# A top-2 expert layer taken in two halves of the tokens, with less of its slot table zeroed

**Profile.** How to read it: one execution, slowest core, us unless ns; L and a number is a source line. 1 busy time by engine, 2 the same in 40 slices (tenths; PEclk the granted TensorE clock), 3 DMA queues, 4 the chain that set the end, 5 groups by cost and what they waited for, 6 DMA issues and landing times.

```text
span 1295.0 us, 18213 instructions
## 1 busy us (share of the span) xinstructions
PE 1005.1 (78%) x6398; PEld 499.3 (39%) x6398; DVE 783.3 (60%) x1540; ACT 624.2 (48%) x1235; POOL 380.7 (29%) x575
## 2 busy tenths in 40 slices
PE   6699799999675917547999999887999997305881
PEld 2366444444553615422333333763222223303550
DVE  6866876675431000398888882578888883912445
ACT  5565356666221403233777776722777775201330
POOL 7437500000154412340000001331111113673553
PEclk9699889999787968866999999986999999557996
DMA  5900333323412099133333110023333213011113
GB/s 148 188 8 1 126 123 134 135 83 83 130 37 56 27 180 136 56 90 122 113 100 117 64 54 2 1 68 109 120 117 103 72 39 98 5 52 48 53 54 101
DMA packets 107954, 108.55 MB, mean 84 GB/s; under 512 B 12476, under 2 KB 89206, under 8 KB 107783
## 3 DMA queue, kind: packets, MB, share of 16 engines
q1 hardware_dynamic: 79417, 87.81, 22.7%
q10 hardware_dynamic: 22240, 11.62, 6.2%
q0 software_dynamic: 6208, 7.96, 2.2%
HBM read 66.26 MB, written 45.08 MB: 86 GB/s over the span
## 4 chain that ended last, share of the span: by engine, by line
PE 60%; DVE 17%; issue 6%; POOL 6%; ACT 5%; DMA 4%; ACTq 3%; SPq 0%; POOLq 0%; DVEq 0%
PE PS L788 13%; PE PS L772 13%; PE PS L745 8%; DVE negm L1453 5%; PE PS L594 4%; PE PS L1009 4%; PE PS L599 3%; ACTq L1188 3%; PE PS L896 3%; PE PS L890 2%; DVE X L1308 2%; PE PS L775 2%; PE PS L748 2%; POOL slots L2065 2%; DVE bn L1297 1%
## 5 line engine op out<-in xcount | busy, mean ns | idle before, releaser
L1453 DVE TENSOR_REDUCE negm<-PS 128x2 f32<-128x1024 f32 (+3 forms) x384 | 406.4, 1087 | 96.6 <-PE PS L745 52.2
L1130 ACT ACTIVATE arena<-PS 128x512 f32<-128x512 f32 (+3 forms) x768 | 364.9, 549 | 176.8 <-PE PS L775 115.7
L772 PE MATMUL PS<-arena 128*128 128x512 bf16 (+3 forms) x768 | 234.6, 363 | 6.6 <-ACT arena L1130 5.3
L788 PE MATMUL PS<-arena,VPAD 128*32 128x512 f32 (+3 forms) x1536 | 185.2, 553 | 0.1
L745 PE MATMUL PS<-arena 32*128 32x512 bf16 (+3 forms) x768 | 143.5, 375 | 30.6 <-DVE negm L1453 27.7
L2093 POOL CAST nmp<-negm 128x16 bf16<-128x16 f32 x48 | 9.2, 193 | 400.5 <-DVE negm L1453 261.3
L745 PEld LDWEIGHTS PS<-arena 32*128 32x128 bf16 x768 | 36.2, 91 | 219.5 <-DVE negm L1453 123.7
L772 PEld LDWEIGHTS PS<-arena 128*128 128x128 bf16 x768 | 68.5, 98 | 116.6 <-ACT arena L1130 51.8
L594 PE MATMUL PS<-arena,W 128*128 128x512 f32 x144 | 83.4, 714 | 8.5 <-ACT arena L1055 6.0
L599 PEld LDWEIGHTS PS<-W,arena 128*128 128x128 f32 x672 | 83.3, 202 | 15.6 <-issue 6.4
L599 PE MATMUL PS<-W,arena 128*128 128x128 f32 x672 | 86.1, 288 | 4.0 <-DVE arena L1397 2.0
(11 more groups left out here) (308 smaller groups left out, 1526.2 us busy)
## 6 DMA issues: line engine op xcount, KB each, us to landing
arena<-score_q SPq DMA_DIRECT2D x48, 288.0 KB
arena<-score_k SPq DMA_DIRECT2D x48, 288.0 KB
arena<-max_parts SPq DMA_DIRECT2D x48, 256.0 KB
max_parts<-arena SPq DMA_DIRECT2D x36, 256.0 KB, 2.9
slots<-zeros ACTq DMA_DIRECT2D x3, 2795.0 KB, 45.3
score_k<-arena SPq DMA_DIRECT2D x36, 128.0 KB
score_q<-arena SPq DMA_DIRECT2D x12, 384.0 KB
arena<-rows_y SPq DMA_DIRECT2D x16, 256.0 KB, 4.8
```

The source lines that it names most:

```text
L772: mm = pe.matmul(PS[:, b, q0:S], OK[s][:, r, kt * P:(kt + 1) * P], OQ[s][:, r, q0:S], start=True, stop=True)
L788: mm = pe.matmul(PS[32 * r:32 * r + 32, 7, q0:S], VP[:, u, kt, r, :], PB[:, kt % 2, r, q0:S], start=(kt == 0), stop=True, skip_group_check ...
L1130: act.activation(PB[:, kt % 2, r, q0:S], PS[:, 4 + use % 3, q0:S], ACT.Exp, scale=slope(u % G, r) if o["slope"] else 1.0).then_inc(exped, 1)
L1453: vec.tensor_reduce(negm[:, u % 2, 2 * rp:2 * rp + 2, qt], PS[:, 2 * (use % 2):2 * (use % 2) + 2, 0:nk], AX.X, ALU.max, negate=True).then_ ...
```

**Starting point.**

- median of three runs: 1296.2 us (1296.06 to 1296.9)
- the profiled execution, its span: 1296.29 us, 1295.0 us
- busy share PE, DVE, ACT, POOL: 78%, 60%, 48%, 29%
- chain that ended last: PE, DVE, ScalarE's DMA issues (ACTq): 60%, 17%, 3%
- the zeroing (three issues), from issue to landing: 45.3 us median
- layer 1's first expert tile on the chain: load, five transposes: 2.90 us, 1.31 us
- one scatter of 128 rows on GpSimd (L2065, L2077): 0.98 us, 1.00 us
- last scatter to `slots3` on the chain, landing; then a tile's load: 2.30 us, 1.94 us
- TensorE idle ahead of the attention's row maxima (L745), released by VectorE's reduction (L1453): 27.7 us in 384 jobs

**Reference program.**

```python
xn = _layernorm(x, ln_gamma, ln_beta)
xf = xn.reshape(-1, D)                                   # 2048 x 128
logits = jnp.clip(xf @ router_w.T, -CLAMP, CLAMP)
...
probs = jnp.clip(probs, ROUTER_EPS, 1.0)
topk_p, topk_i = jax.lax.top_k(probs, TOP_K)             # two experts of eight
dense_gate = jnp.zeros((N, N_EXPERTS), probs.dtype).at[jnp.arange(N)[:, None], topk_i].add(topk_p)
for eid in range(N_EXPERTS):
    xe = xf * dense_gate[:, eid:eid + 1]
    gu = xe @ gate_up_w[eid].T                           # 128 -> 2 x 256
    gate, up = jnp.split(gu, 2, axis=-1)
    out = out + (jax.nn.silu(gate) * up) @ down_w[eid].T
return x + out.reshape(B, S, D)                          # then x + that, LayerNorm
```

**Patch.**

`slots3`, the counts, the table of tiles, the tile loop and the end are made in two halves of 1,024 tokens: 23 tiles each, 46 instead of 39. GpSimd's program still does the scatters of the first half, those of the second, and then the tiles. SyncE loads tiles of the first half once that half's scatters have landed. The zeroing in `experts1` goes; instead SyncE zeroes 128 rows behind each expert's last row, eight DMAs for each half, whose addresses come from the counts. The end of lanes 0 and 1 is put into beats 34 to 43 of the tile loop on VectorE (GpSimd: tiles 34 and 39). TensorE reads a tile's expert number one beat earlier. In all three attentions the transposition of a unit's output stands one slot later.

```diff
+PARTS3 = 2
+TOKENS3 = B * S // PARTS3
+TILES = 2 * NT // PARTS3 + E - 1
+PLACES3 = TOKENS3 + P
+SLOTS3 = PARTS3 * E * PLACES3 + P
+ALL3 = PARTS3 * TILES
+END_BEATS = {34: (0, "first"), 35: (0, "tot"), 36: (0, "statistics"), 38: (0, "normalised"),
+             39: (1, "first"), 40: (1, "tot"), 41: (1, "statistics"), 43: (1, "normalised")}
+END_TILES = {34: 0, 39: 1}
...
         def output_unit(t):
-            return (t - 12) // 8 if t >= 12 and (t - 12) % 8 == 0 else None
+            return (t - 13) // 8 if t >= 13 and (t - 13) % 8 == 0 else None
...
+            for part in range(PARTS3):
+                sp.wait_ge(*V.at(WHOLE, f"t{part}.tail"))
+                for e in range(E):
+                    at = nc.values_load(tail_at[0:1, part * E + e:part * E + e + 1], engines=[mybir.EngineType.SP], ...)
+                    load(zeroed3, slots3[bass.ds(at, P)], zeros[:])
+                for g in range(2 * part // PARTS3, 2 * (part + 1) // PARTS3):
+                    sp.wait_ge(scattered3[g], 16 * NT)
+                sp.wait_ge(zeroed3, 16 * (1 + E * (part + 1)))
+                sp.wait_ge(*V.at(WHOLE, f"t{part}.row"))
+                for t in range(part * TILES, (part + 1) * TILES):
+                    if t >= NTILE:
+                        sp.wait_ge(hidden3, t - NTILE + 1)
+                        sp.wait_ge(named3, t - NTILE + 1)
+                    at = nc.values_load(row_at[0:1, t:t + 1], engines=[mybir.EngineType.SP], ...)
+                    load(tile_in[t % NTILE], x3[t % NTILE], slots3[bass.ds(at, P)])
+                    if t == TILES + NTILE:
+                        rows_back(0)
...
                 pe.wait_ge(ffn3_in, 48)
-                pe.wait_ge(*V.at(WHOLE, "t3.row"))
+                pe.wait_ge(*V.at(WHOLE, f"t{PARTS3 - 1}.row"))
+                experts = {0: expert_of(0)}
...
                         pe.transpose(PS[:, 2 * (t % 4), 0:P], x3[t % NTILE][:, 0:D], ident).then_inc(turned3, 1)
+                        if t + 1 < ALL3:
+                            experts[t + 1] = expert_of(t + 1)
...
-                    if r == 1 and k == B - 1:
-                        n = SLOTS3 // P // 3
-                        act.wait_ge(*PO.at(WHOLE, "zeros"))
-                        for i in range(3):
-                            act.dma_start(slots3.rearrange("(p n) d -> p n d", p=P)[:, i * n:(i + 1) * n], zeros[:].unsqueeze(1).broadcast_to([P, n, ROW3])
-                                          ).then_inc(zeroed3, 16)
...
             def scatter3(g):
-                if g == 0:
-                    pool.wait_ge(zeroed3, 16 * 3)
...
+                    if PARTS3 == 2 and beat in END_BEATS:
+                        end_step(*END_BEATS[beat])
```

More of the change, by code:

```diff
@@ L31 @@
 ROW3 = D + 2
-TILES = 2 * NT + E - 1
-SLOTS3 = E * B * S + P
+PARTS3 = 2
[7 more added lines that the diff above has]
+END_TILES = {34: 0, 39: 1}
 NTILE = 8
@@ L89 @@
                   "{0}both {0}m2 {0}s0 {0}s1 {0}at {0}o0 {0}o1 {0}d0 {0}d1 {0}to"])
+TILE_STEPS = "{0}tail {0}gt {0}n {0}le {0}to {0}ge {0}e {0}expert {0}w {0}own {0}skip {0}at {0}row"
 VECTOR_WHOLE = words(" ".join([
@@ L95 @@
     "bq l2.b l2.w l2.c q3.n q3.a q3.m q3.p q3.r q3.q vk.s vv.c vv.o vq0 vq1 l2.bo",
-    " ".join(GATES.format(f"g{g}.") for g in range(2)), "t3.gt t3.n t3.le t3.to t3.ge t3.e t3.expert t3.w t3.own t3.skip t3.at t3.row"]))
+    GATES.format("g0."), TILE_STEPS.format("t0.") if PARTS3 == 2 else "", GATES.format("g1."), TILE_STEPS.format(f"t{PARTS3 - 1}.")]))
 SCALAR_WHOLE = words("s1.exp vk.t vk.w g0.exp g1.exp")
@@ L134, in rest @@
 def rest(turns):
-    return range(-LEAD + turns.count("R"), JOBS + 5)
+    return range(-LEAD + turns.count("R"), JOBS + 6)
 class Steps:
@@ L308, in build_program @@
         rw3, lng = sb("rw3", [P, E]), sb("lng", [P, 2])
-        lnr, steps3, upto, tile3 = sb("lnr", [P, 2, D]), sb("steps3", [P, 16]), sb("upto", [P, E, E]), sb("tile3", [P, 2, TILES])
-        base3, share3, place3 = sb("base3", [P, E]), sb("share3", [P, 2, NT]), sb("place3", [P, 2, NT])
+        lnr, steps3, upto, tile3 = sb("lnr", [P, 2, D]), sb("steps3", [P, 16]), sb("upto", [P, E, E]), sb("tile3", [P, 1 + PARTS3, TILES])
+        base3, share3, place3 = sb("base3", [P, 2 * PARTS3, E]), sb("share3", [P, 2, NT]), sb("place3", [P, 2, NT])
         to3, name3 = sb("to3", [P, 2, NT], U32), sb("name3", [P, NTILE], U32)
@@ L314, in build_program @@
         ahead, own3 = sb("ahead", [P, TILES, E]), sb("own3", [P, TILES, E])
-        expert_at, row_at = sb("expert_at", [P, TILES], I32), sb("row_at", [P, TILES], I32)
+        expert_at, row_at = sb("expert_at", [P, PARTS3 * TILES], I32), sb("row_at", [P, PARTS3 * TILES], I32)
+        tail_at = sb("tail_at", [P, PARTS3 * E], I32)
         slots_x = nc.dram_tensor("slots_x", (SLOTS, ROW), F32, kind="Internal").ap()
@@ L333, in build_program @@
             sem(n) for n in ("l2_in", "l2w_in", "l3_in", "l3w_in", "ffn3_in", "route3_in"))
-        zeroed3, scattered3 = sem("zeroed3"), sem("scattered3")
+        zeroed3, scattered3 = sem("zeroed3"), [sem(f"scattered3_{g}") for g in range(2)]
         tile_in, returned3 = [sem(f"tile_in{i}") for i in range(NTILE)], [sem(f"returned3_{i}") for i in range(NTILE)]
@@ L378, in output_unit @@
         def output_unit(t):
-            return (t - 12) // 8 if t >= 12 and (t - 12) % 8 == 0 else None
+            return (t - 13) // 8 if t >= 13 and (t - 13) % 8 == 0 else None
         def slots():
-            return range(-LEAD, JOBS + 5)
+            return range(-LEAD, JOBS + 6)
         ring_use, ring_freed, score_use = {}, [], {}
@@ L532, in sync_program @@
             load(zeroed, slots_x.rearrange("(p n) d -> p n d", p=P), zeros[:, 0:ROW].unsqueeze(1).broadcast_to([P, SLOTS // P, ROW]))
+            load(zeroed3, slots3[SLOTS3 - P:SLOTS3], zeros[:])
             load(zeroed, rows_y.rearrange("(p n) d -> p n d", p=P), zeros[:, 0:D].unsqueeze(1).broadcast_to([P, 2 * NT, D]))
@@ L566, in sync_program @@
                 load(ffn3_in, we3[:, :, 512 + f * D:512 + f * D + D], args["L3_ffn_down_w"].rearrange("e (f p) d -> f p e d", p=P)[f])
[L567 to L581, removed]
+            def rows_back(part):
+                for i in range(NTILE):
+                    sp.wait_ge(returned3[i], 16 * (((part + 1) * TILES - 1 - i) // NTILE + 1))
+                for c in range(part * B // PARTS3, (part + 1) * B // PARTS3):
+                    for n in range(2):
+                        load(found3[c], lanes[c].found[:, n], rows_y.rearrange("(n c j p) d -> n c p j d", n=2, c=B, p=P)[n, c])
@@ L582, in sync_program, with store @@
+            def store(c):
                 sp.wait_ge(*V.at(c, "e.ln"))
                 sp.dma_start(out_tiles[:, c * CT:(c + 1) * CT, :], lanes[c].X).then_inc(out_done, 16)
+            for part in range(PARTS3):
+                sp.wait_ge(*V.at(WHOLE, f"t{part}.tail"))
+                for e in range(E):
+                    at = nc.values_load(tail_at[0:1, part * E + e:part * E + e + 1], engines=[mybir.EngineType.SP], min_val=0, max_val=SLOTS3 - P,
+                                        skip_runtime_bounds_check_because="a count is at most the tokens of the part")
+                    load(zeroed3, slots3[bass.ds(at, P)], zeros[:])
[7 more added lines that the diff above has]
+                        sp.wait_ge(named3, t - NTILE + 1)
+                    at = nc.values_load(row_at[0:1, t:t + 1], engines=[mybir.EngineType.SP], min_val=0, max_val=SLOTS3 - P,
+                                        skip_runtime_bounds_check_because="the row is clamped to the last tile of the table")
+                    load(tile_in[t % NTILE], x3[t % NTILE], slots3[bass.ds(at, P)])
+                    if t == TILES + NTILE:
+                        rows_back(0)
@@ L584, in sync_program @@
+            if PARTS3 == 2:
+                store(0)
+                store(1)
+            rows_back(PARTS3 - 1)
+            for c in range((PARTS3 - 1) * 2, B):
+                store(c)
             sp.wait_ge(out_done, 16 * B)
@@ L983, in places3 @@
                 mm = pe.matmul(pos[:, 0:NT // 2], bf["tri"][:], M1b[:, tiles.start:tiles.stop], start=True, stop=True)
-                for j in range(tiles.start):
+                for j in range(0 if PARTS3 == 2 else tiles.start):
                     mm = pe.matmul(pos[:, 0:NT // 2], onesb[:], M1b[:, j:j + 1].broadcast_to([P, NT // 2, E]),
@@ L990, in places3, with expert_of @@
                                    start=False, stop=True, skip_group_check=True)
-                if g == 1:
-                    for j in range(NT):
-                        mm = pe.matmul(pos[:, NT // 2], onesb[:], M1b[:, j], start=(j == 0), stop=(j == NT - 1))
+                counted = tiles if PARTS3 == 2 else range(g * NT)
+                for j in counted:
+                    mm = pe.matmul(pos[:, NT // 2], onesb[:], M1b[:, j], start=(j == counted.start), stop=(j == counted.stop - 1))
                 mm.then_inc(*T.did(WHOLE, f"g{g}.pos"))
```

(111 more changed lines are left out.)

**After the run.** Run time went down by 4.1%.

| | before | changed |
|---|---|---|
| median | 1296.55 us (4 runs, 1296.06 to 1302.04) | 1245.16 us (4 runs, 1240.74 to 1248.19) |
| ratio, 95% interval | | 0.9592, [0.9549, 0.9634] |
| span of the profiled execution | 1295.0 us | 1246.9 us |
| layer 1's experts: end of the first round's last activation to the first copy of the second round (452.64 to 491.06; 453.16 to 458.53) | 38.4 us | 5.4 us |
| attentions of layers 2 and 3, first maxima to last output | 225.8 + 221.3 us | 222.8 + 216.7 us |

A round is four of layer 1's eight experts; a return is GpSimd's scatter of one tile's results to `rows_y`, and a period the time from one return to the next.

What follows compares the result with a forecast made beforehand. In both places one engine's queue, not arithmetic, was taken to hold the end. Gains of 33 us (layer 1's experts), 16 us (last layer) and 5 us (attentions) make 54 us, giving 1242 us; expected range 1225 to 1259 us.

Steps and rivals of the forecast that it cites:

- The zeroing: Layer 1's experts: ScalarE's 36.6 us of issuing goes, the next expert's load and transposes stay; about 33 us gained.
- The output transposition one slot later: Attentions: two neighbouring waits for a bank loosen; 5 us counted of the 27.7 us TensorE waits there.
- The tail with two lanes instead of four: End of the last layer: two lanes' ends, 3.64 us each, leave it; 7.3 us gained.
- The tile loop: Last layer, between the scatters and the lanes' ends: several gains and costs, together a gain of 8.3 us.
- head start: Last layer: tiles begin after the first half's last scatter (1148.75) instead of the second's (1168.60), 19.9 us earlier.
- seven more tiles: Last layer: the halves add them at the period of 2.23 us each, costing 15.6 us.
- early reading of the expert's number: Last layer, TensorE: reading it a beat earlier gives back some 0.25 us for each of 46 tiles, 11 us.
- ring: Last layer: the eight tile places fill while GpSimd finishes its second scatters; with SyncE's eight zeroings between halves, costs 4 us.
- inserted steps: Last layer: two lanes' end work, moved in among the tiles, costs about 3 us.

**Why the prediction came out in the sum, and where a step of it was off.**

The kernel went from 1296.55 to 1245.16 us; 1242 us was forecast. The main cause is ScalarE's instruction queue. Before, it was held from 454.43 to 491.02 us by issuing the three DMAs of 2,795 KB that zero the table, and the second four experts' first rows, which ScalarE must copy, waited behind them. With those same DMAs issued by SyncE and nothing else changed the kernel took 1265.04 us, 28.4 us less than before beside it: more than half of the whole gain, without halves, and with all the bytes still moved. In the changed kernel, which does not move them, ScalarE's stop is 33.0 us shorter.

- **The zeroing, 33 us forecast: right in size, wrong in what stays.** From the end of the last activation to that copy it took 38.4 us before and 5.4 us after. The forecast took the 36.6 us of the issue and left the next rows' load and transposes, 2.90 and 1.31 us less what had begun. What stays on the chain is the first four experts' last second product (4.73 us) and the transposes (0.56 us); the load is not on it. That the sizes agree is luck. The Trainium skill, "DMA: Bandwidth & Descriptors", section "Issuing engines are not separate DMA queues", says that DMAs started by different engines share the same 16 DMA engines, and that spreading them over engines saves only the time for initiating them, which is "usually small relative to the DMA itself". The first half agrees with the trace: with the zeroing on SyncE, a landing of GpSimd's scatters behind it took 5.85 us, and 2.10 us in the changed kernel without those bytes. That the time is small does not hold for this fill: the issue held the queue for 36.6 us, and a DMA landed 45.3 us (median) after its issue.
- **The output transposition one slot later, 5 us forecast: right.** The three attentions got 6.5 us shorter together. With it put back alone they were 631.6 us again instead of 626.0 us, and TensorE's wait for VectorE's reductions rose from 19.1 to 26.0 us.
- **The tail with two lanes instead of four, 7.3 us: right.** From the last return (GpSimd's scatter of a tile's results) to the end it took 23.8 us before and 16.5 us after.
- **The tile loop, a gain of 8.3 us forecast from head start, seven more tiles, early reading of the expert's number, ring and inserted steps: wrong, it gave 1.2 us.** The step said that GpSimd's late start fills the ring of eight tiles and costs 4 us together with the zeroings between the halves, after which TensorE's shortened period would hold. But GpSimd, which returns no tile before the second half's scatters are through, stays the last engine from then on: 44 of the 46 returns go through its own chain of 2.01 us, a conversion of the row numbers, 0.77 us until the scatter that reads them starts, and the scatter. The other two waited for results behind a gap in the tile loads. Moving the conversion one tile ahead, which cuts that wait to 0.17 us, brought the loop from 98.1 to 80.0 us and the kernel to 1232.38 us.
- **The same, by its terms.** The head start was put at 19.9 us. The line taken for the second half's last scatter (1168.60) is its last but one; the last begins at 1169.88, so 21.1 us were to be had, and the tile loads did start 21 us earlier. But the first return could only move up to the last scatter, from 16.8 to 2.0 us behind it: 14.8 us. The early reading gave 6.4 us instead of 11 us. Seven more tiles at 2.01 us cost 14.1 us (15.6 forecast) and the two lanes' steps that GpSimd does inside the loop 2.7 us (3 forecast). The gap in the loads, while SyncE zeroes rows for the second half, cost 2.3 us, and 0.9 us are spread over other periods.
- **The early reading of the expert's number, 0.25 us of each period: TensorE got more, the loop less.** With GpSimd's wait gone, TensorE's first products came 1.88 us apart, where they had been 2.23 us apart before, 0.35 us less. The loop's period fell only from 2.22 to 2.06 us on average (with the tokens in one part again, where the loop has no other difference), as GpSimd's chain of 2.01 us held it.

So the halves themselves, which the change is named for, brought nothing: with one part again the kernel took 1247.34 us, and the last layer 168.2 us, against 168.5 us with them. Their 19.9 us (12.7 us by an earlier first return, 7.2 us by two lanes' ends) went into seven more tiles, the gap in the loads and GpSimd's steps for the ends. The last layer's whole gain, 8.2 us, is had with one part as well, 6.4 us of it between first and last return (84.5 to 78.1 us), where the early reading is the only difference. With GpSimd's conversion moved ahead in both forms, the halves were worth 10 us of the last layer (160.2 against 150.2 us).

The sum came out because the zeroing is most of it. The last layer gave 8.2 us where 16 us were forecast, and by the profiled spans the kernel gained 48.1 us of the 54 us forecast; the medians, 51.4 us apart, stand nearer to the forecast.

The Trainium skill, "GPSIMD Engine Reference", section "Instruction dispatch", says that two GpSimd instructions in a row are no barrier between its cores, and that a wait on the producer's completion semaphore belongs between a write and its reader. The kernel has that wait, and the trace shows 0.77 us of idle time there behind a conversion that takes 0.2 us; with other work between the two it was down to 0.17 us.

**What to carry to other kernels.**

Issuing a DMA can hold the engine that issues it, here for 36.6 us: look in the chain of waits for time of an engine's queue, and give large fills to a queue that nothing waits for. When work is started earlier on one engine, sum up what the last engine of the pipeline does in program order; if its own period times the count is longer than what is left, the head start is lost, whatever the others gain. GpSimd, which wrote the row numbers and read them in its next instruction, sat idle for 0.77 us each time and for 0.17 us with a scatter in between, so put the next item's preparation ahead where the program allows it.

**What was not expected.**

Three equal zeroing DMAs took 0.97, 16.03 and 19.53 us to issue on ScalarE's queue: the first is cheap, the next ones hold it. On SyncE the three together took 36.78 us, so it does not lie with ScalarE. At the start of the kernel before, SyncE's queue shows the same: 2,580 KB of zeros were issued in 0.59 us, and 2,048 KB right behind them took 14.77 us.

A single slot by which a transposition moved, without any work more or less, shortened the two attentions without a causal mask by 3.0 and 4.6 us, and not the causal one (185.4 before, 186.5 us after). Why the causal one gains nothing no run shows.

The gap in the loads also cost clock. Stretches of the changed kernel around it (from and to; length; busy time and number of instructions of PE, PEld, DVE, ACT, POOL; granted clock; DMA):

```profile
1160.00:1164.00 4.00, 3.82 (x20) 2.21 (x19) 1.95 (x6) 1.69 (x4) 2.39 (x5) 1.00 0.31 85
1164.00:1171.50 7.50, 1.04 (x4) 0.23 (x3) 0.36 (x2) 0.85 (x2) 4.07 (x8) 0.85 0.30 86
1171.50:1175.50 4.00, 3.94 (x11) 2.53 (x12) 0.97 (x3) 0.42 (x2) 1.96 (x4) 0.50 0.39 93
1175.50:1180.00 4.50, 4.50 (x25) 3.00 (x23) 2.32 (x8) 2.12 (x5) 1.39 (x3) 0.94 0.07 17
```

After TensorE had sat idle for 6.48 us, it worked at 0.50, the lower level of 1.2 GHz, for the first 4 us; the first product took 1.91 us there, where others take 1.02 to 1.12 us. With the conversion ahead, the granted clock was 1.00 (2.4 GHz) over the whole loop.
